# Batch 0's keys from ScalarE's queue, two subtractions and one store moved, the last batch normalised by 128 rows

## The chip, the cores and the metric

The kernel runs on one core of one Trainium2 chip. Its engines are TensorE (PE in the profile; PEld is its weight load), VectorE (DVE), ScalarE (ACT), GpSimd (POOL) and SyncE (SP, which only issues DMAs here). The metric is the device time of one execution in microseconds; lower is better. Three runs of the kernel before gave 1329.36 us as the median, 1328.62 to 1331.53 us.

## The reference

Sixteen batches of 512 rows of 256 numbers pass one layer of attention with 16 heads and one feed-forward layer, each with a residual and a normalisation behind it.

```python
q, k, v = split_heads(x @ Wq + bq), split_heads(x @ Wk + bk), split_heads(x @ Wv + bv)
scores = einsum('bhqd,bhkd->bhqk', q, k) * scale + alibi_slopes(16)[:, None, None] * pos[None, :]
x = layernorm(x + (softmax(scores) @ v) @ Wo + bo)          # heads merged before Wo
probs = softmax(x @ Wr.T)                                   # 8 experts, only the last is used
y = (gelu(x @ W1[7] + b1[7]) @ W2[7] + b2[7]) * probs[:, 7:8]
out = layernorm(x + y)
```

## The kernel before

A matrix in 32 bits is split into a high part that TensorE takes in one pass and a low part, the rest (`xt_hi`, `xt_lo`; `q_parts`, `k_parts`); a product is then three products (high by high, high by low, low by high). ScalarE writes the high part and VectorE subtracts it to get the low one.

**Attention** runs in slots of 64 steps (`STEPS`), one per batch and one ahead (`FIRST` = -1). In slot s, TensorE does at each step one score product for the exponentials of batch s (`scores_for_exp`, into `ps_exp`, L616), at every second step a pair of score products for the row maxima of the next batch (`scores_for_max`, into `ps_max`, L645), and in between the projections of the batch after that (`fill_part`, `ps_side`, L674 to L676), values, output product and transposed maxima (`nm`, L709). VectorE reduces each pair in `ps_max` to maxima (`row_max`, L1026), two buffers in turn; ScalarE takes the exponentials (L874). All engines run their own fixed lists of instructions, in the order of the step tables at the head of the file: `HIGH_AT` says behind which step ScalarE makes the two halves of `xt_hi` (19 and 27), `LOW_AT` where VectorE makes those of `xt_lo` (22 and 29, `input_low`, L1083), and `USES` where a projection stands (the first at step 31, its first half at 27).

Queries and keys have to change their layout, 16 rows a head. They go to memory (`save`, L419: two DMAs of 256 KB, high and low part) and come back into stacks `qs` and `ks` (`load`, L432: six DMAs for queries and six for keys, each waiting for both saves of its kind). `f` is the half of the heads. SyncE issues all of it in one list, so whatever waits there holds back what stands behind.

**Before slot -1** the projections of batch 0 are made at once (L602 to L604), ScalarE and VectorE split them (L899, L1020), SyncE saves and loads them, half 0 in two portions of two columns (`first_landed`), and loads the input of batch 1 into `xt`. In **slot -1** TensorE does the maxima of batch 0 and, at steps 31 to 59, the eight halves of batch 1's projections (`second_projection`, L660 to L662), which need both halves of `xt_lo` from the first on. `maxima` (L443) sends the rows of maxima into `qs`, and TensorE's first product for the exponentials in slot 0 waits for them.

**Feed-forward** takes a batch per `f_slot`. The second product gives four tiles of 128 rows, one after another (L829); behind each, VectorE adds the bias, gates and adds the residual, and takes moments (`epilogue`, L1160 to L1173). Once all four are there GpSimd makes the reciprocal root for the four columns (add, L1330; power, L1332), VectorE normalises the four tiles (`f_normalise`, L1181), and SyncE stores the batch in one DMA of 512 KB (`f_store`, L589). For the last batch nothing else is left behind this.

## Time and profile before

| what | value |
|---|---|
| median of three runs | 1329.36 us |
| the profiled execution | 1330.95 us |
| its span, first to last instruction | 1329.1 us |
| TensorE busy | 1278.9 us, 96% |
| VectorE busy | 1036.5 us, 78% |
| ScalarE busy | 838.6 us, 63% |
| GpSimd busy | 244.5 us, 18% |

The span is cut in 40 slices on the page, and TensorE is below 90% in the first (40%), in one in the middle and in the last (70%). DVE stands near 80 to 90% for the sixteen slots of attention and at some 60% in the feed-forward part. A row of a timeline gives start and duration; the idle time in brackets is what the engine waited before it, and for whom. All times are counted from the start of the span.

### The profile page before, as it was taken

Reading aid. Unit: us, or ns where it says so; the run is one execution under the profiler, and the core shown is the slowest. Engines: PE = TensorE matmul, PEld = TensorE weight load, DVE = VectorE, ACT = ScalarE, POOL = GpSimd, SP = SyncE. Lnnn points to the kernel's source line nnn. Section 1 sums busy time; section 2 is a strip of 40 time slices with the busy share of each in tenths; the row PEclk is TensorE's granted clock in tenths of the full one; section 3 lists DMA queues with packets and bytes.
Section 4 is the critical chain, followed back from the end, with each engine's and each line's share of the span. In section 5 each row is a group of like instructions: output and inputs, shape, how many; then the busy total and the mean of one; then the engine's idle time right before and its main releaser. Section 6 shows DMA issues by size and latency. Waiting matters only on the chain.

```text
span 1329.1 us, 23172 instructions
## 1 busy us (share of the span) xinstructions
PE 1278.9 (96%) x8071; PEld 753.7 (57%) x8071; DVE 1036.5 (78%) x1539; ACT 838.6 (63%) x1491; POOL 244.5 (18%) x199
## 2 busy tenths in 40 slices
PE   4899999999999999999999999898999999999997
PEld 3434344444443444444444444346899999999997
DVE  5878888888889888888888988854956656656665
ACT  2278888787787887877878778776333333333331
POOL 0000102112021021120211211213422222222221
PEclk8699999999999999999999999999999999999999
DMA  6866758758677677586766776722121211221120
GB/s 192 149 120 129 159 106 183 156 114 192 138 150 154 120 184 158 116 184 129 167 146 123 175 151 121 197 63 86 39 93 48 83 59 47 73 69 47 59 83 32
DMA packets 119060, 159.30 MB, mean 120 GB/s; under 512 B 20488, under 2 KB 64920, under 8 KB 118936
## 3 DMA queue, kind: packets, MB, share of 16 engines
q1 hardware_dynamic: 118976, 158.22, 52.2%
q8 instruction: 48, 0.79, 0.3%
q14 instruction: 36, 0.29, 0.1%
HBM read 97.34 MB, written 50.99 MB: 112 GB/s over the span
## 4 chain that ended last, share of the span: by engine, by line
PE 83%; DVE 13%; ACT 2%; DMA 1%; issue 1%; SPq 1%; POOL 0%; POOLq 0%; DVEq 0%; ACTq 0%
PE ps_exp L616 16%; PE ps_pv L626 16%; PE ps_max L806 13%; PE ps_max L829 13%; DVE mx L1026 7%; PE ps_max L645 6%; PE ps_side L602 4%; PE ps_side L674 3%; PE ps_side L603 2%; PE ps_side L604 2%; PE ps_side L676 2%; PE ps_side L675 2%; DVE xt_lo L1083 1%; PE ps_pv L787 1%; PE ps_exp L772 1%; PE ps_side L709 1%
## 5 line engine op out<-in xcount | busy, mean ns | idle before, releaser
L1026 DVE TENSOR_REDUCE mx<-ps_max 128x2 f32<-128x1024 f32 x512 | 616.9, 1218 | 70.8 <-PE ps_max L645 68.7
L874 ACT ACTIVATE probs<-ps_exp 128x512 f32<-128x512 f32 x1024 | 555.0, 594 | 163.5 <-PE ps_exp L616 160.7
L616 PE MATMUL ps_exp<-qs,ks 52*128 52x512 f32 x1024 | 384.7, 453 | 6.3 <-ACT probs L874 5.9
L645 PE MATMUL ps_max<-ks,qs 50*128 50x512 f32 x1024 | 373.1, 460 | 11.0 <-DVE mx L1026 5.8
L616 PEld LDWEIGHTS ps_exp<-qs,ks 52*128 52x128 f32 x1024 | 158.9, 185 | 297.8 <-ACT probs L874 263.4
L626 PE MATMUL ps_pv<-probs,vals 128*32 128x512 f32 x2048 | 273.6, 606 | 1.1 <-ACT probs L874 1.1
L991 ACT ACTIVATE act_out<-ps_max,b 128x512 f32<-128x512 f32 x128 | 87.9, 689 | 175.6 <-PE ps_max L806 173.4
L829 PE MATMUL ps_max<-w,h_hi 128*128 128x256 f32 x1024 | 191.6, 286 | 0.4 <-DVE h_lo L1223 0.3
L806 PE MATMUL ps_max<-xt_hi,w 128*128 128x512 f32 x512 | 182.3, 401 | 2.6 <-DVE xt_lo L1203 2.6
L829 PEld LDWEIGHTS ps_max<-w,h_hi 128*128 128x128 f32 x1024 | 161.1, 190 | 4.4 <-issue 0.5
L645 PEld LDWEIGHTS ps_max<-ks,qs 50*128 50x128 f32 x1024 | 148.9, 190 | 21.4 <-DVE mx L1026 14.3
L829 PE MATMUL ps_max<-w,h_lo 128*128 128x256 f32 x512 | 144.7, 283 | 0.0
L1220 DVE CAST h_hi<-act_out 128x512 fp32r<-128x512 f32 x128 | 58.0, 455 | 101.1 <-ACT act_out L991 100.3
L1289 POOL TENSOR_TENSOR ctx_rows<-ctx_rows,inv_wide 128x1024 f32<-128x1024 f32 x16 | 38.0, 2377 | 484.5 <-DMA inv_wide<-inv_dram 484.5
L1316 POOL TENSOR_TENSOR h_lo<-act_out,h_hi 128x512 fp32r<-128x512 f32 x64 | 83.1, 1298 | 222.9 <-DVE h_hi L1220 222.9
L806 PEld LDWEIGHTS ps_max<-xt_hi,w 128*128 128x128 f32 x512 | 96.7, 189 | 22.4 <-issue 3.4
L806 PE MATMUL ps_max<-xt_lo,w 128*128 128x512 f32 x256 | 100.5, 393 | 0.0
L829 PEld LDWEIGHTS ps_max<-w,h_lo 128*128 128x128 f32 x512 | 97.2, 190 | 0.0
L626 PEld LDWEIGHTS ps_pv<-probs,vals 128*32 128x32 f32 x2048 | 40.3, 108 | 90.5 <-issue 76.8
L1293 POOL TENSOR_TENSOR ct_lo<-ctx_rows,ct_hi 128x512 fp32r<-128x512 f32 x32 | 41.5, 1299 | 174.7 <-ACT ct_hi L886 174.7
L674 PE MATMUL ps_side<-xt_hi,w_hi 128*128 128x512 f32 x112 | 56.2, 502 | 3.5 <-DVE xt_lo L1083 3.5
L991 ACT ACT_TABLE_LOAD x16 | 20.5, 1283 | 52.7 <-PE ps_max L806 52.7
(138 smaller groups left out, 1467.2 us busy)
## 6 DMA issues: line engine op xcount, KB each, us to landing
qs<-q_parts_dram SPq DMA_DIRECT2D x186, 128.0 KB, 4.4
ks<-k_parts_dram SPq DMA_DIRECT2D x186, 128.0 KB, 4.4
q_parts_dram<-q_parts SPq DMA_DIRECT2D x64, 256.0 KB, 5.4
k_parts_dram<-k_parts SPq DMA_DIRECT2D x64, 256.0 KB, 3.0
rows_to_turn<-attn_out SPq DMA_DIRECT2D x18, 512.0 KB, 4.7
xt<-in_inputs_turned SPq DMA_DIRECT2D x16, 512.0 KB, 6.3
ctx_rows<-ctx_t SPq DMA_DIRECT2D x256, 32.0 KB
inv_wide<-inv_dram SPq DMA_DIRECT2D x32, 256.0 KB
```

The costliest lines, as they stand in the source:

```text
L602: nc.tensor.matmul(out, l_hi, r_hi, start=i == 0, stop=False)
L616: nc.tensor.matmul(ps_exp[u % 2][:], ks[e][low:low + ROWS_EXP, c, kt * P:(kt + 1) * P], qs[e][low:low + ROWS_EXP, c, :], start=True, stop= ...
L626: last = nc.tensor.matmul(ps_pv[32 * j:32 * j + 32, :], vals[e][:, kt, 4 * g + j, :], probs[:, 4 * (tick % 2) + j, :], start=kt == 0, stop ...
L645: last = nc.tensor.matmul(ps_max[n % 2][:, odd, :], qs[e][low:low + ROWS_MAX, c, qt * P:(qt + 1) * P], ks[e][low:low + ROWS_MAX, c, :], st ...
L674: nc.tensor.matmul(ps_side[:], w_hi[:, k, part, at], xt_hi[:, part], start=part == 0, stop=False)
L806: last = nc.tensor.matmul(bank, l[:, c, i * P:(i + 1) * P], r[:, c, :], start=c == 0 and k == 0, stop=c == CH - 1 and k == 2)
L829: last = nc.tensor.matmul(ps_2[t % 2][:, t // 2, :], l[e][:, c, ts], r[:, c, :], start=c == 0 and l is h_hi and r is w2_hi, stop=c == HC - ...
L874: nc.scalar.activation(probs[:, u % 8, :], ps_exp[u % 2][:], ACT.Exp).then_inc(exp_done, 1)
L991: nc.scalar.activation(act_out[:, i % 4, :], bank, ACT.Gelu, bias=b1[:, i:i + 1]).then_inc(f1_act, 1)
L1026: nc.vector.tensor_reduce(mx[:, c // 4, qt, :].rearrange("p (o c) -> p o c", o=2)[:, :, c % 4:c % 4 + 1], ps_max[n % 2][:], AX_X, ALU.max) ...
L1220: nc.vector.tensor_copy(h_hi[1 - e][:, i, :], act_out[:, i % 4, :]).then_inc(h_high, 1)
L1316: nc.gpsimd.tensor_tensor(h_lo[1 - e][:, i, :], act_out[:, i % 4, :], h_hi[1 - e][:, i, :].bitcast(F32), ALU.subtract).then_inc(h_low[0], 1)
```

## The change

Four edits go together.

1. The eighteen loads of batch 0's keys (three times six) are issued by ScalarE, not SyncE. ScalarE issues six behind its four projections and twelve behind the values and the last weight, ahead of batch 1's `xt_hi`. SyncE keeps the loads of the queries.
2. `xt_lo` of batch 1 is made by GpSimd, not by VectorE within slot -1. In all later slots VectorE makes the second half of `xt_lo` behind step 27 instead of 29.
3. In slot -1 the first rows of maxima and the loads behind them are issued ahead of the save of batch 1's second queries.
4. For the last batch, GpSimd makes the reciprocal root and VectorE normalises tile by tile, the first three ahead of the next tile's epilogue, and SyncE stores each tile with a DMA of its own.

```diff
-LOW_AT = {22: 0, 29: 1}
+LOW_AT = {22: 0, 27: 1}
...
+        def load_stack(eng, k, a, e, f, columns=range(PAIRS // CH), signal=None):
+            dram, stack, blocks = ((q_parts_dram, qs, (Q_HIGH, Q_LOW)), (k_parts_dram, ks, (K_HIGH, K_LOW)))[k]
+            eng.wait_ge(saved[k][f], a * 32 + 32)
+            c, cs = 4 * f + columns[0], len(columns)
+            for part in range(2):
+                first, times = blocks[part]
+                for odd in range(2):
+                    for again in range(times):
+                        row = HALF * odd + (first + again) * HEAD_DIM
+                        eng.dma_start(stack[e][row:row + HEAD_DIM, c:c + cs, :].bitcast(F32),
...
...
                     wait(sync, exp_full, s * STEPS + STEPS // 2)
-                    if s == FIRST:
-                        save(s + 2, 1, 0)
-                    else:
+                    if s != FIRST:
                         load(s + 2, e, 0, which=(0,))
                 if within(s, -1, BATCH - 2):
                     maxima(s, 1 - e, 0)
...
                     load(s + 2, e, 0, which=(0, 1) if s == FIRST else (1,))
-                    if s != FIRST:
-                        save(s + 2, 1, 0)
+                    save(s + 2, 1, 0)
...
-            load(0, 0, 0, (0, 1), first_landed[0])
+            load(0, 0, 0, (0, 1), first_landed[0], which=(0,))
...
-            load(0, 0, 0, (2, 3), first_landed[1])
-            load(0, 0, 1)
+            load(0, 0, 0, (2, 3), first_landed[1], which=(0,))
+            load(0, 0, 1, which=(0,))
...
+            def f_store_last():
+                for t in range(TILES):
+                    sync.wait_ge(f_ln_done, BATCH + t)
+                    sync.dma_start(out_view[BATCH - 1][:, t, :], f_normed[:, t, :]).then_inc(out_saved, 16)
...
-            f_store(BATCH - 1)
-            sync.wait_ge(out_saved, BATCH * 16)
+            f_store_last()
+            sync.wait_ge(out_saved, (BATCH - 1 + TILES) * 16)
...
                 first_projection(i)
+            load_stack(act, 1, 0, 0, 0, (0, 1), first_landed[0])
             act.wait_ge(cleared, 4)
             first_value(0)
             first_value(1)
             weight_high(3)
+            load_stack(act, 1, 0, 0, 0, (2, 3), first_landed[1])
+            load_stack(act, 1, 0, 0, 1)
...
-                    if u in LOW_AT and has_a(s):
+                    if u in LOW_AT and has_a(s) and s != FIRST:
                         input_low(LOW_AT[u], s + 2)
...
+            def f_normalise_last(t):
+                dve.wait_ge(f_ln_rstd, (BATCH - 1 + t) * 2 + 2)
+                if t == 0:
+                    dve.wait_ge(out_saved, (BATCH - 1) * 16)
+                nc.vector.tensor_scalar(f_normed[:, t, :], f_res[:, t, :], f_moments[:, t, 0:1], f_rstd[:, t:t + 1],
+                                        ALU.subtract, ALU.mult).then_inc(f_ln_done, 1)
...
                     if has_f and i in EPILOGUE_BEHIND:
+                        if not has_n:
+                            f_normalise_last(EPILOGUE_BEHIND.index(i))
                         epilogue(s, e, EPILOGUE_BEHIND.index(i) + 1)
...
-            dve.wait_ge(f_ln_rstd, BATCH * 2)
-            f_normalise(BATCH - 1)
+            f_normalise_last(TILES - 1)
...
+            for i in range(CH):
+                pool.wait_ge(xt_high, 2 + i + 1)
+                nc.gpsimd.tensor_tensor(xt_lo[:, i], xt[:, i], xt_hi[:, i].bitcast(F32), ALU.subtract).then_inc(xt_low, 1)
...
-                if has_f:
+                if has_f and not has_n:
+                    for t in range(TILES):
+                        pool.wait_ge(f_ln_moments, s * TILES + t + 1)
+                        pool.sem_inc(f_pool_through)
+                        nc.gpsimd.tensor_scalar(f_rstd[:, t:t + 1], f_moments[:, t, 1:2], EPS, None, ALU.add).then_inc(f_ln_rstd, 1)
+                        pool.wait_ge(f_ln_rstd, (s + t) * 2 + 1)
+                        nc.gpsimd.tensor_tensor(f_rstd[:, t:t + 1], f_rstd[:, t:t + 1], power[:, 0:1], ALU.pow).then_inc(f_ln_rstd, 1)
+                elif has_f:
...
```

ScalarE's list from the last projection before slot -1 to `xt_hi` of batch 1, before:

```order
L899 ACTIVATE k_parts<-ps_max,b_qk 128x512 [waits first_full]
L911 ACTIVATE vals<-ps_exp 128x32x16 [waits first_full,cleared]
L911 ACTIVATE vals<-ps_exp 128x32x16 [waits first_full]
L916 ACTIVATE w_hi<-ctx_rows 128x512 [waits weight_o_in]
L894 ACTIVATE xt_hi<-xt 128x512 [waits x_in]
L894 ACTIVATE xt_hi<-xt 128x512
```

and after the change (`x5` counts equal rows in a row, `waits` names the semaphores):

```order
L905 ACTIVATE k_parts<-ps_max,b_qk 128x512 [waits first_full]
L390 DMA ks<-k_parts_dram 16x2x512 [waits k0_saved]
L390 DMA ks<-k_parts_dram 16x2x512 x5
L917 ACTIVATE vals<-ps_exp 128x32x16 [waits first_full,cleared]
L917 ACTIVATE vals<-ps_exp 128x32x16 [waits first_full]
L922 ACTIVATE w_hi<-ctx_rows 128x512 [waits weight_o_in]
L390 DMA ks<-k_parts_dram 16x2x512 [waits k0_saved]
L390 DMA ks<-k_parts_dram 16x2x512 x5
L390 DMA ks<-k_parts_dram 16x4x512 [waits k1_saved]
L390 DMA ks<-k_parts_dram 16x4x512 x5
L900 ACTIVATE xt_hi<-xt 128x512 [waits x_in]
L900 ACTIVATE xt_hi<-xt 128x512
```

Eighteen DMAs stand ahead of the two `xt_hi` now; the last twelve are also behind the last weight.

VectorE's list from the bias to the first part of batch 1's queries in slot -1, before:

```order
L1148 TENSOR_TENSOR bo<-ps_pv,bo 128x256 [waits bo_full]
L1026 TENSOR_REDUCE mx<-ps_max 128x2 [waits max_full] x5
L1083 TENSOR_TENSOR xt_lo<-xt,xt_hi 128x512 [waits xt_high]
L1026 TENSOR_REDUCE mx<-ps_max 128x2 [waits max_full] x3
L1083 TENSOR_TENSOR xt_lo<-xt,xt_hi 128x512 [waits xt_high]
L1026 TENSOR_REDUCE mx<-ps_max 128x2 [waits max_full] x4
L1141 SCALAR_TENSOR_TENSOR q_parts<-ps_side,b_qk,q_parts 128x512 [waits part_high]
L1026 TENSOR_REDUCE mx<-ps_max 128x2 [waits max_full] x4
L1141 SCALAR_TENSOR_TENSOR k_parts<-ps_exp,b_qk,k_parts 128x512 [waits part_high]
```

and after:

```order
L1157 TENSOR_TENSOR bo<-ps_pv,bo 128x256 [waits bo_full]
L1035 TENSOR_REDUCE mx<-ps_max 128x2 [waits max_full] x12
L1150 SCALAR_TENSOR_TENSOR q_parts<-ps_side,b_qk,q_parts 128x512 [waits part_high]
L1035 TENSOR_REDUCE mx<-ps_max 128x2 [waits max_full] x4
L1150 SCALAR_TENSOR_TENSOR k_parts<-ps_exp,b_qk,k_parts 128x512 [waits part_high]
```

The two `xt_lo` are gone from between the first nine maxima. GpSimd has them ahead of its first work in slot 1:

```order
L1286 TENSOR_TENSOR w_lo<-ctx_rows,w_hi 128x512 [waits vo_hi] x2
L1315 TENSOR_TENSOR xt_lo<-xt,xt_hi 128x512 [waits xt_high,power_set,bo_ready]
L1315 TENSOR_TENSOR xt_lo<-xt,xt_hi 128x512 [waits xt_high]
L1306 TENSOR_TENSOR ctx_rows<-ctx_rows,inv_wide 128x1024 [waits inv_landed]
L1292 TENSOR_TENSOR x_res<-x_res,bo 128x1024 [waits xres_in]
```

VectorE around `xt_lo` in a later slot (slot 1), before:

```order
L1026 TENSOR_REDUCE mx<-ps_max 128x2 [waits max_full] x3
L1083 TENSOR_TENSOR xt_lo<-xt,xt_hi 128x512 [waits xt_high]
L1057 SCALAR_TENSOR_TENSOR m_parts<-ps_side,m_parts 8x512 [waits nm_high]
L1026 TENSOR_REDUCE mx<-ps_max 128x2 [waits max_full] x3
L1083 TENSOR_TENSOR xt_lo<-xt,xt_hi 128x512 [waits xt_high]
L1026 TENSOR_REDUCE mx<-ps_max 128x2 [waits max_full]
L1033 SCALAR_TENSOR_TENSOR q_parts<-ps_side,b_qk,q_parts 128x512 [waits part_high]
```

and after:

```order
L1035 TENSOR_REDUCE mx<-ps_max 128x2 [waits max_full] x3
L1092 TENSOR_TENSOR xt_lo<-xt,xt_hi 128x512 [waits xt_high]
L1066 SCALAR_TENSOR_TENSOR m_parts<-ps_side,m_parts 8x512 [waits nm_high]
L1035 TENSOR_REDUCE mx<-ps_max 128x2 [waits max_full] x2
L1092 TENSOR_TENSOR xt_lo<-xt,xt_hi 128x512 [waits xt_high]
L1035 TENSOR_REDUCE mx<-ps_max 128x2 [waits max_full] x2
L1042 SCALAR_TENSOR_TENSOR q_parts<-ps_side,b_qk,q_parts 128x512 [waits part_high]
```

The second `xt_lo` stands behind the second of the three maxima, one earlier.

VectorE's last rows, from the epilogue of tile 2 of the last batch, before:

```order
L1160 TENSOR_TENSOR ffn<-ps_max,b 128x256 [waits f2_full]
L1167 SCALAR_TENSOR_TENSOR f_out<-ffn,gate,residual_rows 128x256 [waits f_ln_done,f2_read]
L1170 BN_STATS f_stats<-f_out 128x6 [waits gated]
L1173 BN_AGGR f_moments<-f_stats 128x2 [waits f_ln_stats]
L1160 TENSOR_TENSOR ffn<-ps_max,b 128x256 [waits f2_full]
L1167 SCALAR_TENSOR_TENSOR f_out<-ffn,gate,residual_rows 128x256 [waits f_ln_done,f2_read]
L1170 BN_STATS f_stats<-f_out 128x6 [waits gated]
L1173 BN_AGGR f_moments<-f_stats 128x2 [waits f_ln_stats]
L1181 TENSOR_SCALAR f_out<-f_out,f_moments,f_rstd 128x256 [waits out_saved,f_ln_rstd]
L1181 TENSOR_SCALAR f_out<-f_out,f_moments,f_rstd 128x256 x3
L140 UNCONDITIONAL_BRANCH
```

and after (the row ahead of it normalises tile 0 or 1 in the same way):

```order
L1198 TENSOR_SCALAR f_out<-f_out,f_moments,f_rstd 128x256 [waits f_ln_rstd]
L1169 TENSOR_TENSOR ffn<-ps_max,b 128x256 [waits f2_full]
L1176 SCALAR_TENSOR_TENSOR f_out<-ffn,gate,residual_rows 128x256 [waits f_ln_done,f2_read]
L1179 BN_STATS f_stats<-f_out 128x6 [waits gated]
L1182 BN_AGGR f_moments<-f_stats 128x2 [waits f_ln_stats]
L1198 TENSOR_SCALAR f_out<-f_out,f_moments,f_rstd 128x256 [waits f_ln_rstd]
L1169 TENSOR_TENSOR ffn<-ps_max,b 128x256 [waits f2_full]
L1176 SCALAR_TENSOR_TENSOR f_out<-ffn,gate,residual_rows 128x256 [waits f_ln_done,f2_read]
L1179 BN_STATS f_stats<-f_out 128x6 [waits gated]
L1182 BN_AGGR f_moments<-f_stats 128x2 [waits f_ln_stats]
L1198 TENSOR_SCALAR f_out<-f_out,f_moments,f_rstd 128x256 [waits f_ln_rstd]
L140 UNCONDITIONAL_BRANCH
```

A normalisation with a wait for `f_ln_rstd`, which GpSimd raises, stands ahead of each epilogue.

## Rows read from the trace of the kernel before

**Rows 1.** The page: busy us and share of each engine
```profile
PE 1278.9 (96%) x8071; PEld 753.7 (57%) x8071; DVE 1036.5 (78%) x1539; ACT 838.6 (63%) x1491; POOL 244.5 (18%) x199
```

**Rows 2.** Timeline, TensorE and VectorE, 20 to 60 us: start, us, what
```profile
24.31 1.22 PE L645 MATMUL ps_max<-ks,qs 50*128 50x512 f32 x4 [5.20 <-DMA ks<-k_parts_dram]
...
35.54 0.79 PE L660 MATMUL ps_side<-xt_hi,w_hi 128*128 128x512 f32 x1 [0.84 <-DVE xt_lo L1083]
...
59.86 0.76 PE L616 MATMUL ps_exp<-qs,ks 52*128 52x512 f32 x1 [0.30 <-DMA qs<-m_parts]
...
25.14 5.75 DVE L1026 TENSOR_REDUCE mx<-ps_max 128x2 f32<-128x1024 f32 x5 [5.57 <-PE ps_max L645]
30.81 0.68 DVE L1083 TENSOR_TENSOR xt_lo<-xt,xt_hi 128x512 fp32r<-128x512 f32 x1
```

**Rows 3.** Stretches: busy us of each engine, granted clock, DMA
```profile
20.00:22.00 2.00, 0.00 (x0) 0.00 (x0) 0.00 (x0) 0.00 (x0) 0.74 (x1) 0.89 0.49 140
...
52.00:54.00 2.00, 1.58 (x7) 0.73 (x6) 2.00 (x3) 0.69 (x1) 0.00 (x0) 0.93 0.26 98
...
58.00:60.00 2.00, 1.26 (x6) 0.53 (x5) 2.00 (x3) 0.69 (x1) 0.00 (x0) 0.78 0.19 62
...
68.00:70.00 2.00, 2.00 (x12) 1.22 (x10) 1.17 (x1) 1.08 (x2) 0.00 (x0) 0.66 1.07 141
```

**Rows 4.** TensorE's waits: total us, times, longest
```profile
PE ps_side L674 <- DVE xt_lo L1083: 3.5, 14, 0.3
```

**Rows 5.** Timeline of slot 11, VectorE, ScalarE, TensorE
```profile
669.58 3.55 DVE L1026 TENSOR_REDUCE mx<-ps_max 128x2 f32<-128x1024 f32 x3
...
671.07 0.63 ACT L894 ACTIVATE xt_hi<-xt 128x512 fp32r<-128x512 f32 x1
...
673.78 0.50 PE L674 MATMUL ps_side<-xt_hi,w_hi 128*128 128x512 f32 x1 [0.25 <-DVE xt_lo L1083]
```

**Rows 6.** End: timelines, VectorE and GpSimd; the chain; the DMA's landing
```profile
1314.60 0.42 DVE L1160 TENSOR_TENSOR ffn<-ps_max,b 128x256 f32<-128x256 f32 x1
...
1321.12 0.42 DVE L1160 TENSOR_TENSOR ffn<-ps_max,b 128x256 f32<-128x256 f32 x1 [1.14 <-PE ps_max L829]
...
1324.42 1.38 DVE L1181 TENSOR_SCALAR f_out<-f_out,f_moments,f_rstd 128x256 f32<-128x256 f32 x4 [1.57 <-POOL f_rstd L1332]
...
1323.05 0.23 POOL L1330 TENSOR_SCALAR f_rstd<-f_moments 128x4 f32<-128x4 f32 x1 [10.41 <-DVE f_moments L1173]
1323.36 1.02 POOL L1332 TENSOR_TENSOR f_rstd<-f_rstd,power 128x4 f32<-128x4 f32 x1
...
1315.08 6.02 PE ps_max L829 x48
...
out<-f_out SPq DMA_DIRECT2D x1, 512.0 KB, 2.9
```

**Rows 7.** Timeline of SyncE's queue at the start
```profile
13.51 1.11 SPq L419 DMA_DIRECT2D k_parts_dram<-k_parts  x2
...
19.63 2.75 SPq L432 DMA_DIRECT2D ks<-k_parts_dram  x6
22.43 0.42 SPq L552 DMA_DIRECT2D xt<-in_inputs_turned  x1
```

**Rows 8.** DMA issues of 14.2:15, 21.9:22.3, 24.3:25, 25:25.5 us: KB each, us to landing
```profile
k_parts_dram<-k_parts SPq DMA_DIRECT2D x1, 256.0 KB, 3.9
...
ks<-k_parts_dram SPq DMA_DIRECT2D x2, 64.0 KB, 2.1
...
k_parts_dram<-k_parts SPq DMA_DIRECT2D x2, 256.0 KB, 4.7
...
qs<-q_parts_dram SPq DMA_DIRECT2D x1, 64.0 KB, 4.3
```

**Rows 9.** Issues of query loads, 0 to 45 us: ns min, median, max
```profile
L432 SPq DMA_DIRECT2D qs<-q_parts_dram x18: 334/425/1154, 16.9 to 34.2; - x18
```

**Rows 10.** GpSimd's groups by shape: busy us, mean ns
```profile
L1316 POOL TENSOR_TENSOR h_lo<-act_out,h_hi 128x512 fp32r<-128x512 f32 x64 | 83.1, 1298 | 222.9 <-DVE h_hi L1220 222.9
```

16 lines of the change are left out of this document (3 added, 13 removed).

## Prediction

> **What bounds the kernel now.** I read the page first, then the table of busy time by stretches at both ends, then the timelines of each engine there, then the list of what TensorE waits for. TensorE is busy for 96% of the span [rows 1], so an edit only pays where TensorE waits, or before its stream begins, or behind its last product. There are three such places. At the start, TensorE's first score product for the maxima begins at 24.31 us, 5.2 us after its last work, and waits for the keys [rows 2]; the clock has fallen to its low level (1.2 of 2.4 GHz) in that gap and comes back only at about 52 us [rows 3]. In the steady part one wait repeats: 14 waits for `xt_lo`, 3.5 us in all, 0.25 us each [rows 4, 5]. At the end the chain leaves TensorE at about 1321.1 us and runs through VectorE, GpSimd, VectorE and the store to 1329.1 us [rows 6].
>
> **Start: keys from ScalarE's queue.** SyncE issues six query loads and only then six key loads, the latter from 19.63 to 22.38 us, one per 0.465 us, the last at 21.96 us landing 2.1 us later, and the product starts 0.25 us behind it [rows 2, 7, 8]. The saved keys they read were issued by 14.3 us (1.11 us of issuing from 13.51, whose second part is some 0.3 us long) and landed 3.9 us later, at 18.2 us [rows 7, 8]. ScalarE is done with its four projections by then, so it can issue from 18.2 us, 1.4 us earlier. No row shows ScalarE issuing a DMA: the nearest is SyncE's 0.465 us a piece, and the longest single issue is 1.154 us, under load [rows 9]. I take SyncE's pace. By that the last key load would be issued at 20.55 us and land at 22.65 us. But SyncE, freed of six issues, sends the next `xt` (512 KB) and four saves of 256 KB 2.8 us sooner, at about 19.65 instead of 22.43 us [rows 7], and loads under that traffic took 4.3 us to land instead of 2.1 [rows 8]. I charge 0.3 us of it, as only the last one or two key loads meet it; both ends (0 and over 1.4 us, which takes the gain away) stay for the range. Start of the maxima: 24.3 - 1.1 = 23.2 us.
>
> **Start: `xt_lo` of batch 1 on GpSimd.** VectorE takes maxima at one per 1.134 us (five between 25.14 and 30.81), broken twice by an `xt_lo` of 0.6 us [rows 2]. TensorE then waits 0.84 us for the second one and starts the second batch's projection at 35.54 us, 11.23 us after its first score product [rows 2]. Without the two, the ninth score product can start when seven maxima are read, 25.14 + 7 x 1.134 = 33.1 us, and the projection stands right behind it; with the 0.83 us that a product and its hand-over take (24.31 to 25.14) that is 33.9 us if the maxima began when they do now: 1.6 us less. That holds if GpSimd has `xt_lo` by then. ScalarE has more ahead of `xt_hi` now: three loads of six (8.4 us), three copies of 0.6 us like `xt_hi` [rows 5], and a wait for the second save of keys. That save is issued 2.8 us sooner than its 24.4 us of now, at about 21.6 us, and if it lands 4.7 us later as now [rows 8] it is there at 26.3 us; six issues to 29.1 us, two `xt_hi` of 0.6 us to 30.3 us, and GpSimd's two at 1.3 us each (its time for this shape in [rows 10]) to about 32.5 us. TensorE is ready for it at 33.9 - 1.1 = 32.8 us. So it just fits, with 0.3 us of cover; every microsecond more on ScalarE's queue beyond that is paid in full. The loads for the other half of the keys start some 5 us sooner than now and are needed 3 us sooner; nothing waits for them.
>
> **Start: first rows of maxima ahead of a store.** TensorE's first product for the exponentials waits 0.30 us for these rows [rows 2], which stand behind a save that waits for the third projection. Put ahead they land some 4 us before they are needed, so the 0.3 us goes. What it is moved past is one save of two parts; its next reader is served by a queue that is 2 to 3 us ahead anyway. From the second projection to the first exponential product TensorE's and VectorE's streams are the same 24.0 us as now. Start in all: 1.1 + 1.6 + 0.3 = **3.0 us gained**.
>
> **Steady part: `xt_lo` one maximum earlier.** In one slot VectorE does three maxima from 669.58 us, then `xt_lo`, and TensorE waits 0.25 us for it and goes on at 673.78 us [rows 5]. After the change `xt_lo` stands behind the second of the three, whose end is 671.95 us; its input is ready at 671.70 us [rows 5], so VectorE doesn't wait, by 0.25 us only. `xt_lo` is done at 672.6 us and TensorE doesn't wait. The third maximum is 0.6 us later, at 673.75 us; the product that needs its buffer comes at 674.4 us, so no wait takes the place. VectorE waits for TensorE again a few maxima on, so the whole slot moves up. 14 x 0.25 = **3.5 us gained**; if VectorE had to wait for ScalarE by the same 0.25 us, half would be left, so 1.8 to 3.5.
>
> **End: four parts.** Now: the last tile's first VectorE step at 1321.12, GpSimd's add at 1323.05 (1.93 us later), its power at 1323.36, 1.02 us, the normalising of four tiles 1324.42 to 1325.80 us, then 3.3 us to the end, of which the store's landing is 2.9 us [rows 6]. After the change the last tile's share is one tile, 0.41 instead of 1.38 us, and its store is 128 KB. A transfer of 64 KB landed in 2.1 us [rows 8], so I let the smaller store save 0.8 us. Against this stands a new loop: VectorE must not begin tile t+1 before it has normalised tile t, which waits for GpSimd's add and power on that tile. With p for the power on one column, a round is 1.93 + 0.35 + p + 0.35 = 2.63 + p. TensorE needs 6.02 us for two tiles, 3.0 each [rows 6], so for p above 0.4 us this loop, not TensorE, sets the pace. From the first tile's step at 1314.60 us [rows 6] three rounds follow, then 2.28 + p, 0.41, and 2.5 for the store: the end is 1314.60 + 7.89 + 3p + 2.28 + p + 0.41 + 2.5 = 1327.7 + 4p. The change so depends on p fourfold. On four columns the power takes 1.02 us, the plain add on four columns 0.23 [rows 6]. Lower bound 0.23 (end 1328.6, 0.5 gained), upper bound 1.02 (end 1331.8, 2.7 lost). I take a cost that grows with columns above the floor of the add, (1.02 - 0.23)/4 + 0.23 = 0.43 us, since the power is so much longer than an add on the same four columns: end 1329.4, **0.3 us lost**.
>
> **Sum.** -3.0 - 3.5 + 0.3 = -6.2 us. The span was 1329.1 us and the profiled execution 1330.95 us, so the same execution would give 1324.8; it lies 1.6 us above the median of the runs, 1329.36, from which the forecast is 1329.36 - 6.2 = **1323.2 us**.
>
> **Rivals.** *The power doesn't shrink.* GpSimd takes 1298 ns for 512 columns [rows 10], 2.5 ns a column at most, so three columns less could be worth 0.01 us and the 1.02 us would be a price per instruction. Then p is 1.02, the end is lost by 2.7 us, and the time is 1325.6 us. Against it: the add on the same tile takes 0.23 us, so the price per instruction as such is small. The Trainium skill, "GPSIMD Engine Reference", section 3.1, puts an elementwise operation there at some 2.6 cycles an element above a fixed dispatch; by that rule this rival holds, and normalising in parts loses time. Whether it holds for a power no row here shows.
>
> *The keys come no sooner.* The earlier `xt` and saves hold back the key loads by 1.4 us and more, as loads behind them took 4.3 us instead of 2.1 [rows 8]. The 1.1 us is gone: 1324.3 us, and with the rival above 1326.7. The Trainium skill, "Trainium Kernel Development and Optimization", section Key Constraints, says that DMAs of several queues interleave on the same 16 engines and that issuing from several engines saves issue time alone; by it the gain is at most the 1.4 us of issuing.
>
> *The clock comes back sooner.* It fell at about 21.8 us in the gap of 5.2 us, rose at about 52 us, was low again from 59.5 to about 69 us [rows 3]. The gap is now 4.1 us and the stage behind denser. If the second low stretch is missed, its 9.4 us shrink by some 3 us: 1320.2 us. It can go the other way by as much.
>
> *Slower: ScalarE's queue stalls.* Place: the eighteen key loads ahead of `xt_hi`. With c for one issue, GpSimd's second `xt_lo` is done at 23.5 + 18c. At c = 0.465 this is under the 32.5 us above; from c = 0.86 it eats all gains, and above 1.01 us the kernel is slower by over 0.2%. At 1.154 us, the longest issue in this trace [rows 9], it is 44.3 us instead of 35.5: +8.8 - 0.3 - 3.5 + 0.3 = +5.3, 1334.7 us. Against it: the median issue is 0.425 us even while the DMA engines are full [rows 9].
>
> *It doesn't do what it says* (TensorE's 14 waits stay, as VectorE waits for `xt_hi`): 1325.0 to 1326.7 us.
>
> **How the numbers follow.** Forecast 0.42, power not shrinking 0.27, keys no sooner 0.09, clock 0.09 (half to each side), waits that stay 0.08, ScalarE's stall 0.05. A measurement of this kernel can tell about 0.2% (2.7 us) from no change. Faster than 1326.7: the forecast, nearly all of the second, the good half of the clock and most of the others, 0.80; within: combinations of the second with another, 0.15; slower: the stall, 0.05. The range leaves out the clock's best case with the lower bounds on one side and the stall on the other: 1320.5 to 1327.0.
>
> **What would show it.** The first score product at 23.2 us and the first second-batch projection at 32.8 us, without a wait for GpSimd; ScalarE's issues 0.47 us apart; the first exponential product at 56.9 us with no wait for a DMA; no waits for `xt_lo` in the 14 slots, and a slot 0.25 us shorter; the power on one column at 0.43 us and rounds of 3.1 us at the end. It would be wrong if the power on one column took 1 us, if ScalarE's issues were much longer than SyncE's, or if the clock in 50 to 70 us looked different.

## The result, and the profile after

| what | before | after |
|---|---|---|
| median of 20 runs each, taken together | 1330.03 us (1328.11 to 1331.53) | 1327.16 us (1324.85 to 1330.70) |
| ratio, with its 95% interval | | 0.998 (0.9973 to 0.9987) |
| the profiled execution | 1330.95 us | 1328.92 us |
| its span | 1329.1 us | 1327.1 us |
| TensorE's mean granted clock | 0.982 | 0.982 |

The change gains 2.9 us, 0.2%, where 6.2 us were forecast, and 1327.16 us lies just above the range. The page of the changed kernel, busy us by engine, answers to [rows 1]:

```profile
PE 1280.0 (96%) x8071; PEld 754.3 (57%) x8071; DVE 1035.7 (78%) x1537; ACT 840.2 (63%) x1491; POOL 248.5 (19%) x207
```

The work is the same, with two subtractions moved from VectorE to GpSimd. So the span has to be cut at the points that the prediction named. Each row is a piece of the span between two instructions that every kernel here has; the table is worked out from the timelines, all in us.

| piece | before | after | forecast | measured |
|---|---|---|---|---|
| start of the span to the first score product | 24.31 | 26.89 | -1.1 | **+2.6** |
| to the first second-batch projection | 11.23 | 9.71 | -1.6 | -1.5 |
| to the first exponential product | 24.32 | 23.74 | -0.3 | -0.6 |
| to slot 0's first `xt_lo` | 23.24 | 23.88 | 0 | +0.6 |
| to the last batch's first tile | 1231.50 | 1228.04 | -3.5 | -3.5 |
| to the end of the span | 14.50 | 14.84 | +0.3 | +0.3 |
| sum | 1329.1 | 1327.1 | -6.2 | -2.0 |

The loss sits in the first row. Timelines of the changed kernel, start and duration in us, of the queues and engines at the start (they answer to [rows 2] and [rows 7]):

```profile
16.86 2.67 SPq L390 DMA_DIRECT2D qs<-q_parts_dram  x6
...
18.11 2.77 ACTq L390 DMA_DIRECT2D ks<-k_parts_dram  x6
...
19.58 0.42 SPq L552 DMA_DIRECT2D xt<-in_inputs_turned  x1
...
20.04 0.94 SPq L433 DMA_DIRECT2D q_parts_dram<-q_parts  x2
...
21.03 1.61 SPq L433 DMA_DIRECT2D k_parts_dram<-k_parts  x2
...
22.53 9.81 ACTq L390 DMA_DIRECT2D ks<-k_parts_dram  x10
...
26.89 1.22 PE L651 MATMUL ps_max<-ks,qs 50*128 50x512 f32 x4 [7.35 <-DMA ks<-k_parts_dram]
...
27.72 10.28 DVE L1035 TENSOR_REDUCE mx<-ps_max 128x2 f32<-128x1024 f32 x9 [7.71 <-PE ps_max L651]
...
32.38 1.15 ACT L900 ACTIVATE xt_hi<-xt 128x512 fp32r<-128x512 f32 x2 [9.79 <-issue]
...
33.19 2.50 POOL L1315 TENSOR_TENSOR xt_lo<-xt,xt_hi 128x512 fp32r<-128x512 f32 x2 [9.26 <-ACT xt_hi L900]
...
36.60 0.79 PE L666 MATMUL ps_side<-xt_hi,w_hi 128*128 128x512 f32 x1
```

ScalarE starts its six key loads at 18.11 us, as planned, and is through by 20.88, 1.5 us before SyncE was in [rows 7]. But `xt` and the four saves leave SyncE from 19.58 us, in the midst of them, and the last key loads don't land in 2.1 us as in [rows 8]. The issues of 18.1 to 18.4 us and of 20.5 to 21 us, KB each and median us to landing:

```profile
ks<-k_parts_dram ACTq DMA_DIRECT2D x1, 64.0 KB, 2.4
...
ks<-k_parts_dram ACTq DMA_DIRECT2D x1, 64.0 KB, 6.2
```

The four key loads issued before `xt` landed in 2.4 to 3.9 us, the fifth, behind `xt`, in 5.3 and the last in 6.2 us.

VectorE's maxima are now nine in one piece (10.28 us, 1.14 each), and TensorE reaches the projection at 36.60 us without a wait, since GpSimd's `xt_lo` is ready at 35.69. The row of ten issues in 9.81 us has a wait in it. ScalarE's eighteen issues, ns min, median and max, first and last start:

```profile
L390 ACTq DMA_DIRECT2D ks<-k_parts_dram x18: 309/448/1077, 18.1 to 31.9; - x18
```

Four of the ten were out by 25.4 us, 0.7 us apart. The last six wait for the second save of keys, which left SyncE at 21.6 us as planned but took 8.0 us to land, not 4.7, and they went out from 29.6 us, 0.45 us apart. So `xt_hi` started at 32.38 us, 3.3 us later than I had it, and was still in time, since TensorE was late too.

In the steady part, slot 12 of the changed kernel (answers to [rows 5], which show slot 11):

```profile
722.60 0.63 ACT L900 ACTIVATE xt_hi<-xt 128x512 fp32r<-128x512 f32 x1
...
723.36 0.67 DVE L1092 TENSOR_TENSOR xt_lo<-xt,xt_hi 128x512 fp32r<-128x512 f32 x1
...
723.96 2.36 DVE L1035 TENSOR_REDUCE mx<-ps_max 128x2 f32<-128x1024 f32 x2
...
724.99 0.19 PEld L680 LDWEIGHTS ps_side<-xt_hi,w_hi 128*128 128x128 f32 x1 [0.37 <-issue]
724.99 0.50 PE L680 MATMUL ps_side<-xt_hi,w_hi 128*128 128x512 f32 x1
```

`xt_lo` is done at 724.03 us, 0.96 us before the product, and TensorE waits for nothing there. The 14 waits of [rows 4] are gone from the list of waits.

The end, VectorE's, GpSimd's and SyncE's timelines (answers to [rows 6]):

```profile
1312.26 0.42 DVE L1169 TENSOR_TENSOR ffn<-ps_max,b 128x256 f32<-128x256 f32 x1
...
1314.50 0.58 POOL L1354 TENSOR_TENSOR f_rstd<-f_rstd,power 128x1 f32<-128x1 f32 x1
...
1315.12 0.41 DVE L1198 TENSOR_SCALAR f_out<-f_out,f_moments,f_rstd 128x256 f32<-128x256 f32 x1 [1.12 <-POOL f_rstd L1354]
...
1315.44 0.42 DVE L1169 TENSOR_TENSOR ffn<-ps_max,b 128x256 f32<-128x256 f32 x1
...
1315.56 9.79 SPq L595 DMA_DIRECT2D out<-f_out  x4
...
1321.76 0.42 DVE L1169 TENSOR_TENSOR ffn<-ps_max,b 128x256 f32<-128x256 f32 x1
...
1324.57 0.41 DVE L1198 TENSOR_SCALAR f_out<-f_out,f_moments,f_rstd 128x256 f32<-128x256 f32 x1 [1.08 <-POOL f_rstd L1354]
```

A round is 3.17 us (1312.26, 1315.44, ...): VectorE waits 1.1 us in each for GpSimd's power of 0.57 us. The last tile begins 9.50 us behind the first, against 6.52 us in [rows 6]; that costs 3.0 us and the smaller tail gives 2.6 us back.

### The profile page after: what moved, and what is told of

Its sections match the earlier page's. It is cut to its first block, busy times and chain, and to the rows that moved or that the text cites. A ratio compares the mean times of both kernels' runs of the same rounds, so it can differ in the third digit from the quotient of the medians.

```text
span 1327.1 us, 23184 instructions
## 1 busy us (share of the span) xinstructions
PE 1280.0 (96%) x8071; PEld 754.3 (57%) x8071; DVE 1035.7 (78%) x1537; ACT 840.2 (63%) x1491; POOL 248.5 (19%) x207
## 4 chain that ended last, share of the span: by engine, by line
PE 89%; DVE 6%; ACT 2%; DMA 1%; issue 1%; POOL 0%; ACTq 0%; SPq 0%; POOLq 0%; DVEq 0%
PE ps_exp L622 19%; PE ps_pv L632 18%; PE ps_max L812 13%; PE ps_max L835 13%; PE ps_max L651 7%; PE ps_side L680 4%; PE ps_side L608 4%; DVE mx L1035 3%; PE ps_side L609 2%; PE ps_side L610 2%; PE ps_side L682 2%; PE ps_side L681 2%; PE ps_side L715 1%; PE ps_pv L793 1%; PE ps_exp L778 1%
## 5 line engine op out<-in xcount | busy, mean ns | idle before, releaser
L651 PEld LDWEIGHTS ps_max<-ks,qs 50*128 50x128 f32 x1024 | 149.0, 190 | 25.4 <-DVE mx L1035 15.2
L1000 ACT ACT_TABLE_LOAD x16 | 20.5, 1283 | 52.7 <-PE ps_max L812 52.7
```

The costliest lines, as they stand in the source:

```text
L651: last = nc.tensor.matmul(ps_max[n % 2][:, odd, :], qs[e][low:low + ROWS_MAX, c, qt * P:(qt + 1) * P], ks[e][low:low + ROWS_MAX, c, :], st ...
L1000: nc.scalar.activation(act_out[:, i % 4, :], bank, ACT.Gelu, bias=b1[:, i:i + 1]).then_inc(f1_act, 1)
```

## The experiments

Two theories on the late keys. **Traffic:** the key loads are held by what else moves, above all by `xt` and the saves that left SyncE sooner. **Nothing to win:** twelve loads of 64 KB need about the same time whichever queue issues them. They are not exclusive, and the first experiments undo and hold one thing each. In the diffs, lines with - are the changed kernel's unless another base is named.

### Keys back on SyncE

```diff
-            load_stack(act, 1, 0, 0, 0, (0, 1), first_landed[0])
-            load_stack(act, 1, 0, 0, 0, (2, 3), first_landed[1])
-            load_stack(act, 1, 0, 0, 1)
...
-            load(0, 0, 0, (0, 1), first_landed[0], which=(0,))
+            load(0, 0, 0, (0, 1), first_landed[0])
```

(and so for the two other loads of SyncE)

> The changed kernel with one part undone: all eighteen key loads are issued by SyncE again, behind the query loads. Theory 1 (keys from ScalarE's queue cost time, as the next input and four saves go out sooner and hold the keys back): the first score product is back at 24.3 us (26.9 in the changed kernel), the first second-batch projection at 33.9 us (36.6), the first exponential product at 57.6 us (60.3), and the run is 2.7 us faster than the changed kernel, some 5.5 us faster than before. Theory 2 (the late keys cost nothing in the end, something else holds the start, such as the clock that comes back at 70 us or the subtraction on GpSimd): the first exponential product stays near 60 us and the time near that of the changed kernel.

Measured: 1326.20 us (7 runs), ratio 0.9969 (0.9957 to 0.9980), so 1.0 us below the changed kernel (1.5 by the ratios) and not the 2.7 expected. First score product at 24.48 us, so moving the keys cost 2.4 us there. But the projection came at 34.82 us, only 1.8 us sooner than in the changed kernel, for a new wait stood in front of it. TensorE's timeline:

```profile
32.25 0.79 PE L651 MATMUL ps_max<-ks,qs 50*128 50x512 f32 x2 [0.34 <-DVE mx L1032]
34.09 0.80 PE L651 MATMUL ps_max<-ks,qs 50*128 50x512 f32 x2 [1.05 <-DMA ks<-k_parts_dram]
34.82 0.79 PE L666 MATMUL ps_side<-xt_hi,w_hi 128*128 128x512 f32 x1
```

The ninth score product needs the second portion of keys (columns 2 and 3), which lands at about 34 us. So an earlier start and an earlier `xt_lo` can't simply be added: in this kernel the second portion's landing caps them. And of the 1.6 us that the first exponential product came sooner (58.79 us against 60.34) only 0.5 was left at slot 0's first `xt_lo`; the clock's low stretch there was 13.7 us long here and 10.2 in the changed kernel.

### Input and saves held until the first loads have landed

```diff
+            sync.wait_ge(first_landed[0], LOADS)
             sync.wait_ge(xt_low, 2)
             sync.dma_start(xt[:], xt_view[1]).then_inc(x_in, 16)
```

> The changed kernel with one wait added: SyncE sends the next input and the four saves only when the first twelve loads (six of queries, six of keys) have landed. Theory 1a (the flood of the next input and the saves alone holds the keys back): the first score product comes at 22.9 to 23.2 us, as issuing then sets it. Theory 1b (the twelve loads of 64 KB share some 140 GB/s whichever queues issue them, 786 KB in 5.6 us from 18.2 us on): it comes at about 24.1 us, as before. In both the time is 2.7 to 4 us below the changed kernel's unless the input, now at 23.3 us and later, makes the subtraction on GpSimd late: its end must stay under 33.5 us, else each microsecond is paid.

Measured: 1327.92 us (11 runs), ratio 0.9979 (0.9970 to 0.9988). First product at 24.38 us: with `xt` and the saves out of the way the delay is gone, yet nothing is won against the kernel before (24.31). Busy us of the engines, granted clock, DMA share and GB/s in this kernel:

```profile
20.00:22.00 2.00, 0.00 (x0) 0.00 (x0) 0.00 (x0) 1.13 (x3) 0.00 (x0) 0.88 1.14 159
22.00:24.00 2.00, 0.00 (x0) 0.00 (x0) 0.00 (x0) 0.47 (x1) 1.26 (x1) 0.50 1.02 155
```

The DMA engines are busy twice as much as with one issuing queue ([rows 3]: 0.49) and move hardly more (159 against 140 GB/s). And the price of the hold: ScalarE's last six loads waited for the second save of keys until 31.1 us, so `xt_hi` came at 33.84 us, GpSimd's `xt_lo` done at 37.1, for which TensorE waited 2.6 us; the projection at 37.18 us.

### The old end

The changed kernel with the last batch normalised and stored as before.

```diff
-                        if not has_n:
-                            f_normalise_last(EPILOGUE_BEHIND.index(i))
...
-            f_store_last()
+            f_store(BATCH - 1)
...
-            f_normalise_last(TILES - 1)
+            dve.wait_ge(f_ln_rstd, BATCH * 2)
+            f_normalise(BATCH - 1)
```

> The changed kernel with its last part undone: the last batch is normalised and stored at once, as before. From the trace of the changed kernel the new end costs 0.3 us (from the first tile's step to the end 14.84 us, before 14.50). Theory 1: this run is 0.3 us faster than the changed kernel, which only the spans' ends can show. Theory 2 (the end in parts gains, as its store is smaller): 1 us or more slower.

Measured: 1326.67 us (8 runs), ratio 0.9974 (0.9964 to 0.9985); last stretch 14.57 us against 14.84. So the end in parts loses 0.3 us, in the trace and, within their errors, in the times (-0.5 us). This run is also a second execution of the changed kernel's start and slots, which are the same code: first product at 26.14 us (26.89), last batch's first tile at 1308.23 us (1312.26). Two executions of one code can be 4 us apart, so spans of single profiles don't rank these kernels; pieces and medians do.

### `xt_lo` at step 27 alone

```diff
-LOW_AT = {22: 0, 29: 1}
+LOW_AT = {22: 0, 27: 1}
```

(on the kernel before)

> The kernel before with one edit: VectorE makes the second half of xt_lo behind step 27 instead of 29. In slot -1 VectorE still makes both halves. Theory 1 (14 waits of 0.25 us go and nothing takes their place): the slots shrink by 3.5 us in all, 3.5 us faster than before. Theory 2 (half of it comes back as waits of VectorE for xt_hi, or the start shifts): 1.8 us or less.

Measured: 1324.33 us (5 runs), ratio 0.9958 (0.9944 to 0.9971). **This one number gains some 6 us (3.9 to 7.4 by the interval), twice what the whole change does.** Thirteen slots in a row took 687.9 us, against 692.2 before (from slot 0's `xt_lo` to slot 13's; 688.9 in the changed kernel). The traces show 4.2 us of it in the slots and 0.2 at the first exponential product. Another 1.6 us lies at the start of the feed-forward part, where executions of one code differ by as much (see the clock, below), so how much of the 6 us the edit itself gives above 4.2 is open. In slot -1 the table acts too: the projection follows the first product by 10.73 us instead of 11.23, as TensorE's wait of 0.84 us for the second `xt_lo` [rows 2] is gone and the wait for the second keys, 0.83 us, is what is left.

### The keys on ScalarE alone

The kernel before with only the eighteen key loads moved.

```diff
-            load(0, 0, 0, (0, 1), first_landed[0])
+            load(0, 0, 0, (0, 1), first_landed[0], which=(0,))
...
+            load_stack(act, 1, 0, 0, 0, (0, 1), first_landed[0])
...
+            load_stack(act, 1, 0, 0, 0, (2, 3), first_landed[1])
+            load_stack(act, 1, 0, 0, 1)
```

> The kernel before with one edit: the eighteen key loads are issued by ScalarE, as in the changed kernel; the subtractions, the step table, the rows of maxima and the end are those of before. Theory 1 (moving the issue alone costs time, since the next input and four saves leave SyncE 2.8 us sooner and hold the key loads back): first score product at 26 to 27 us instead of 24.3, second batch's first projection at 37.5 to 38.2 us instead of 35.5, and 2 to 2.7 us slower than before. Theory 2 (the late keys of the changed kernel come from its other edits): first score product at 23 to 24.3 us and no slower than before.

Measured: 1333.48 us (10 runs) beside 1330.57, ratio 1.0023 (1.0014 to 1.0032): slower by 2.9 us. The first product is at 27.13 us, 2.8 us late, and the loss of the median is of that size. TensorE's and ScalarE's timelines:

```profile
22.29 10.83 ACTq L390 DMA_DIRECT2D ks<-k_parts_dram  x10
...
27.13 1.22 PE L654 MATMUL ps_max<-ks,qs 50*128 50x512 f32 x4 [7.18 <-DMA ks<-k_parts_dram]
...
33.17 1.16 ACT L903 ACTIVATE xt_hi<-xt 128x512 fp32r<-128x512 f32 x2 [10.56 <-issue]
```

### A later place for the normalising

In the changed kernel tile t is normalised ahead of tile t+1's epilogue, and so VectorE waits for GpSimd. Here it stands behind it. The first kernel is the one before with step 27 and this end; the second is the one with the keys back on SyncE, with this end.

```diff
-                        if not has_n:
-                            f_normalise_last(EPILOGUE_BEHIND.index(i))
                         epilogue(s, e, EPILOGUE_BEHIND.index(i) + 1)
+                        if not has_n:
+                            f_normalise_last(EPILOGUE_BEHIND.index(i))
```

> The kernel before with step 27 for the second half of xt_lo and the end in parts in another order: tile t is normalised behind the epilogue of tile t+1, so VectorE never waits for GpSimd between tiles. Theory (the loop of VectorE and GpSimd is what the end in parts of the changed kernel pays): from the first tile's step to the end 11.9 us instead of 14.84 in the changed kernel and 14.50 before, and 2.6 us less than the run with step 27 alone, some 6 to 8 us faster than before. Rival (VectorE is too full between TensorE's products, or the four stores get into each other's way): 14 us or more.

> The changed kernel with its keys back on SyncE and the end in that other order (the subtraction on GpSimd and the rows of maxima ahead of the save stay). If the subtraction on GpSimd and the rows of maxima are worth the 0.7 to 0.9 us that the run with the keys on SyncE showed at the first exponential product, this is 0.8 us faster than the kernel before with step 27 and that end; if the clock's two low stretches at the start decide, the two are the same within 1 us.

Measured: 1322.11 us (5 runs), ratio 0.9937 (0.9923 to 0.9950), and 1321.64 us (5 runs), ratio 0.9936 (0.9922 to 0.9949). Timelines of VectorE and GpSimd at the end of the first:

```profile
1308.07 0.42 DVE L1169 TENSOR_TENSOR ffn<-ps_max,b 128x256 f32<-128x256 f32 x1
...
1309.72 0.39 DVE L1169 TENSOR_TENSOR ffn<-ps_max,b 128x256 f32<-128x256 f32 x1
...
1311.73 0.42 DVE L1169 TENSOR_TENSOR ffn<-ps_max,b 128x256 f32<-128x256 f32 x1
...
1314.61 0.42 DVE L1169 TENSOR_TENSOR ffn<-ps_max,b 128x256 f32<-128x256 f32 x1 [0.84 <-PE ps_max L838]
...
1316.26 0.38 DVE L1198 TENSOR_SCALAR f_out<-f_out,f_moments,f_rstd 128x256 f32<-128x256 f32 x1
...
1317.43 0.41 DVE L1198 TENSOR_SCALAR f_out<-f_out,f_moments,f_rstd 128x256 f32<-128x256 f32 x1 [0.79 <-POOL f_rstd L1351]
```

VectorE now waits for TensorE again ahead of the last tile, which begins 6.54 us behind the first, as before the change (6.52). The stretch to the end is 11.93 us, 2.6 us less than before and 2.9 less than in the changed kernel. The two kernels can't be told apart in time. Once the keys are on SyncE, GpSimd's `xt_lo` and the earlier rows of maxima bring the first exponential product 0.6 us sooner in the traces (58.61 us against 59.23), and the medians differ by 0.5 us, which is less than either interval.

The kernel before itself, once more:

> The kernel before once more, for its profile on this chip. If the stage at the start of the feed-forward part and the slots vary by themselves, as the clock falls there or not, its slots or that stage differ from the first profile by 1 to 2 us with the same code; if not, all stretches agree within 0.3 us.

Measured: 1330.31 us, span 1328.5; first product 24.40 us, projection 11.22 us behind it, thirteen slots 691.7 us, end 14.53 us. The pieces that the change touches repeat within 0.5 us, and the four kernels with the keys on ScalarE and no hold lose 1.8 to 2.8 us at the first product, so that loss is no scatter.

### How much of the late keys is ScalarE's own queue

In the run with the hold, ScalarE went on issuing further key loads from 20.95 us. To take these away, only the first six stay on ScalarE, with the hold and without it; then with the hold and the late end.

```diff
-            load(0, 0, 0, (2, 3), first_landed[1], which=(0,))
-            load(0, 0, 1, which=(0,))
+            load(0, 0, 0, (2, 3), first_landed[1])
+            load(0, 0, 1)
...
-            load_stack(act, 1, 0, 0, 0, (2, 3), first_landed[1])
-            load_stack(act, 1, 0, 0, 1)
```

> The changed kernel with only the first six key loads on ScalarE's queue (the other twelve go back to SyncE), and with SyncE's load of batch 1's input, and so the four saves behind it, held until the first keys and queries have landed. In the run with the hold and all eighteen on ScalarE the first score product stood at 24.38 us, but there ScalarE went on issuing further key loads from 20.95 us, so a rival cause was left: those loads, not the rate, held the first six back. Nothing else is in the queues now. Theory (twelve loads of 64 KB in flight move at about 150 GB/s whichever queue issues them, so issuing from two queues gains nothing): first score product again at 24.2 to 24.5 us. Rival (it was ScalarE's own further loads): the six loads land in 2.1 us as before, the last issued at about 20.5, and the product is at 22.9 to 23.4 us. Batch 1's high part is then made at about 28.4 us, GpSimd has the low part at 31.6 us, so second-batch projection at about 34.7 us in the theory and 33.3 in the rival. Time 1325.5 to 1327.5 us with the theory, 1 us less with the rival.

> The same with no hold: the first six key loads on ScalarE, and SyncE's input load and four saves leave 2.8 us sooner, as in the changed kernel. It tells how much of the delay of the changed kernel's first product (26.89 and 26.14 us in two executions) is from the input and the saves, and how much from ScalarE's own further loads. Theory: nearly all from the input and the saves (1.5 MB against 0.1 MB issued in that time), so first product at 25.8 to 26.9 us. Rival: ScalarE's further loads, then below 25 us.

> The first of these kernels with the last batch's tiles normalised one tile later (tile t behind the epilogue of tile t+1), a candidate for the fastest. Both theories: end stretch 11.9 us instead of 14.9, so 2.6 to 3 us less than the first of these kernels; 1322 to 1324 us with the theory on the start, 1321 to 1323 with the rival. The two fastest so far were 1321.6 and 1322.1 us.

| kernel | first product | projection | time |
|---|---|---|---|
| six, hold | 23.88 us | 35.74 us | 1327.24 us (10 runs), 0.9980 (0.9970 to 0.9989) |
| six, no hold | 26.49 us | 36.20 us | 1325.67 us (1 run) |
| six, hold, late end | 23.43 us | 35.81 us | 1324.12 us (4 runs), 0.9951 (0.9934 to 0.9968) |

Without the hold nothing changes (26.49 against 26.89 and 26.14): `xt` and the saves are what delayed the keys. With it, and with ScalarE's further loads gone too, the first product comes 0.4 and 0.9 us sooner than in the kernel before. But most of that isn't the edit's: SyncE's first query load, which no edit here touches, left at 16.41 and 16.30 us in these executions and at 16.92 in the kernel before. From that load to the first product it is 7.39 us before, 10.03 in the changed kernel, 7.63 with the hold and all eighteen loads on ScalarE, and 7.47 and 7.13 us in these two. So 0.3 us at most is won, and "nothing to win" is nearly right. The reason stands in the landing of the last key load of the first of these two, KB and us:

```profile
ks<-k_parts_dram ACTq DMA_DIRECT2D x1, 64.0 KB, 3.7
```

It takes 3.7 us beside the query loads of the other queue, where it took 2.1 us behind them [rows 8]; that gives back the 1.5 us by which it was issued sooner. It doesn't last either. TensorE's and SyncE's timelines of the first of the three:

```profile
23.65 0.40 SPq L553 DMA_DIRECT2D xt<-in_inputs_turned  x1
...
23.88 0.92 PE L652 MATMUL ps_max<-ks,qs 50*128 50x512 f32 x4 [3.47 <-DMA ks<-k_parts_dram]
...
30.18 2.75 SPq L390 DMA_DIRECT2D ks<-k_parts_dram  x6
...
35.02 0.80 PE L652 MATMUL ps_max<-ks,qs 50*128 50x512 f32 x2 [2.86 <-DMA ks<-k_parts_dram]
```

The second keys are issued up to 32.9 us and TensorE waits 2.9 us for them. The late end again took 11.91 us.

### The second keys on ScalarE too

Is it SyncE's list that is late, or the traffic? The last kernel, with ScalarE issuing the second six as well, behind a wait for the first landing.

```diff
+            act.wait_ge(first_landed[0], LOADS)
             load_stack(act, 1, 0, 0, 0, (2, 3), first_landed[1])
-            load_stack(act, 1, 0, 0, 1)
```

> The last kernel (six key loads on ScalarE, input load held, late end), with the second six key loads on ScalarE's queue as well, behind a wait for the first loads' landing; the third six stay on SyncE. In the two kernels with the hold and six loads on ScalarE the first product stood at 23.4 and 23.9 us, 0.5 to 1 us sooner than ever before, but TensorE then waited 2.9 and 3.4 us for the second portion of keys, which SyncE issued last in its list, by 32.6 to 32.9 us. Theory (the list of SyncE is what is late): first product again at 23.4 to 23.9 us, no wait for keys of columns 2 and 3, second-batch projection 9.7 us behind it at 33.1 to 33.7 us, first exponential product 24.0 us later at 57.1 to 57.7 us, time 1320 to 1322 us. Rival (the traffic is what is late: input, four saves and both portions share the same rate of 150 GB/s for such loads): the second portion of queries or the input's low part comes late instead, the projection stays at 34.5 us or later, and the time is 1322 to 1324 us as with the last kernel.

Measured: 1324.16 us (5 runs), ratio 0.9951 (0.9937 to 0.9966). First product 23.63 us (6.92 us behind the first query load, 0.5 us less than before), projection 35.46 us: the rival came true. TensorE's and the queues' timelines:

```profile
23.40 3.76 ACTq L390 DMA_DIRECT2D ks<-k_parts_dram  x6
...
25.98 6.82 SPq L390 DMA_DIRECT2D qs<-q_parts_dram  x12
...
34.73 0.79 PE L652 MATMUL ps_max<-ks,qs 50*128 50x512 f32 x2 [2.84 <-DMA qs<-q_parts_dram]
```

The keys are now in time and the queries of the same columns come late, by 2.84 us. Their last load was issued at 29.6 us, 2.9 us before the last key load of the kernel above, but took 5.1 us to land instead of 2.5. Between the first landing and the ninth product, `xt` (0.5 MB), four saves (1 MB) and twelve loads have to move, and whichever stands last is what TensorE waits for, at 34 to 35 us. In all the kernels with the first product at 23.4 to 24.6 us, the projection came between 34.7 and 37.2 us.

## Why the prediction was wrong

**The step that failed is "Start: keys from ScalarE's queue".** It gave -1.1 us and the trace shows +2.6; moved alone it costs 2.9 us in the times. I had seen the earlier `xt` and saves, and the row of 4.3 us for a load under such traffic, and charged 0.3 us "as only the last one or two key loads meet it". Two met it, as assumed, but the product waits for the last one, so what the last one meets is the whole price: 6.2 us to land instead of 2.1, 4.1 us on a lead of 1.5 us. The sum left out a second cost: the key loads now share the DMA engines with the query loads of the other queue, and with the input held the last one still took 3.1 to 3.8 us. That is 1.0 to 1.7 us of the 4.1, and it alone takes back most or all of the lead; the other 2.4 to 3.1 us are the input's and the saves'. How much of that is the input's and how much the saves' wasn't separated. The rival "the keys come no sooner" named this mechanism and priced it at losing the gain, 1.1 us; nothing bounded it there, and 1.4 us was taken for the end of the range only because it takes the gain away. The Trainium skill, "Trainium Kernel Development and Optimization", section Key Constraints, says that queues of several engines interleave on the same 16 DMA engines and that several issuers save issue time only. The runs agree and go further: at most 0.5 us of the saved issue time was won, since the loads in flight together landed more slowly (3.1 to 3.8 us instead of 2.1).

**A cap was overlooked.** The sum added 1.1 and 1.6 us, with the remark that the loads behind the first six are needed 3 us sooner and that nothing waits for them. The runs with step 27 and the keys on SyncE show a wait of 0.5 to 1.1 us for just these at about 34 us, and those with an early first product one of 2.8 to 3.4 us, for these or for the queries of the same columns. With it the projection comes at 34.7 us at the earliest of all runs, 0.8 us before [rows 2] and not 2.7.

**`xt_lo` of batch 1 on GpSimd** was right in size (-1.5 for -1.6) but under other circumstances: TensorE was late, so that the loads were there. With the keys on time it is -0.9 to -1.0 (10.34 and 10.24 against 11.23 us), most of which the table with step 27 brings as well (10.39 to 10.73), so that little was its own. The path to it was off: `xt_lo` was ready at 35.7 us, not 32.5. The term that was too small is the landing of the second save of keys, 4.7 us in the sum and 8.0 measured, as this save stood in the same traffic; TensorE's own delay hid it. The rival "ScalarE's queue stalls" did not come true in its terms: the median issue took 0.448 us, and the time was lost in a wait for that save. But its effect, a late `xt_hi`, was there.

**Rows of maxima ahead:** the wait of 0.30 us is gone, and from the projection to the first exponential product it is 23.7 to 24.0 us in all runs with this edit but one, against 24.3 without it, again but one; in both exceptions, 24.9 us each, the clock was low through the whole stretch. That is -0.6 in the changed kernel and -0.4 in most others; right.

**Steady part:** right as to the waits, 14 of them, -3.5 us to the last batch. It gave more in the other runs: thirteen slots took 687.3 to 687.9 us in ten kernels with step 27 and 688.9 in the changed one, so -3.3 to -4.8 against 692.2, where 13 x 0.25 is 3.25. What makes the 0.9 to 1.5 us more of those ten is open: the run with the old end has the changed kernel's slots instruction by instruction and took 687.4, so it isn't the code.

**End:** +0.3 as forecast, of two misses that nearly cancel. The power on one column took 0.57 us, not 0.43, which fourfold is +0.6; against it the span ends 2.1 us behind the last normalising, not 2.5. The rival "the power doesn't shrink" is out: 1.02 us for four columns and 0.57 for one (0.76 us for the first of the four in the kernels with the late end). The Trainium skill, "GPSIMD Engine Reference", section 3.1, has a cost per element above a fixed dispatch. There is a fixed part here too, some 0.42 us, but each column costs 0.15 us (both estimates from these two rows), far above the 2.5 ns a column of `h_lo` [rows 10]; by the page's figure three columns less would have saved nothing that can be seen, and the measurement decides.

**The clock** shifts the rest. Before, it is low from 21.6 to 52.3 us and from 59.1 to 69.4, in the changed kernel from 22.7 to 53.5 us and from 60.3 to 70.5. The later end goes with the +0.6 us ahead of slot 0; that it is the cause isn't shown, as that piece took 22.9 us in the kernel before run again. It matters more in other runs: the second low stretch was 13.6 to 13.7 us long in the first run with the keys on SyncE and in the last two kernels, where it was 10.2 before, and there the piece took 24.9 to 25.0 us. At the start of the feed-forward part it may fall again, or not. Busy us, granted clock, DMA share and GB/s there, of the kernel before, then of the one with step 27 alone:

```profile
908.00:912.00 4.00, 2.60 (x19) 0.54 (x18) 0.00 (x0) 2.82 (x7) 2.11 (x2) 1.00 0.03 9
912.00:916.00 4.00, 3.42 (x14) 3.33 (x15) 0.42 (x1) 3.97 (x6) 0.44 (x1) 0.57 0.15 33
```

```profile
908.00:912.00 4.00, 3.82 (x25) 3.35 (x26) 2.30 (x4) 3.42 (x5) 1.23 (x1) 1.00 0.20 50
912.00:916.00 4.00, 4.00 (x22) 3.45 (x22) 3.97 (x7) 1.80 (x3) 1.45 (x2) 1.00 0.33 116
```

The stretch from slot 13's first `xt_lo` to the first row that writes `gate` took 154.8 us in the one and 153.2 in the other; the changed kernel's profile has 154.6, the same code with the old end 153.1. So one code shows both, 1.5 us apart. The rest up to the last batch's first tile is the same in all, 384.5 to 384.6 us. The two executions of the changed kernel's code, 4.0 us apart at the last batch, differ by 1.1 us up to slot 0, by 1.4 in the slots and by 1.5 here. Over the changed kernel's 20 runs the time falls by some 0.6 us for each 0.001 of mean clock (1324.85 us at 0.984, 1330.70 at 0.979). Whether the medians of the kernels differ in how often the clock falls there stays open.

## What to carry to other kernels

Moving a DMA issue to an idle queue moves everything behind it on the old queue too: price the last of the moved transfers by its landing under that traffic, not by its issue, and look at which transfer is needed next before adding a second gain to the first. Before taking a step's wait away, ask whether two gains pass the same later gate, here the second keys' landing. Where a small computation on another engine is needed per tile, take its result one tile later; the same parts in the other order cost 0.3 us or gained 2.6.
